# Third stage: three products of ones and the identity behind each of the first eight scores

## The chip, the cores and the metric

The kernel runs on one Trainium2 chip, on 8 cores at once. Each core computes one of eight independent inputs of 512 tokens by 128 features, with all the weights, and no core waits for another. A time is that of the slowest core, in microseconds (us) on the device. TensorE multiplies matrices, VectorE reduces and combines, ScalarE applies functions, GpSimd fills and combines, and SyncE issues the loads. TensorE's clock is granted at one of two levels, 1.2 or 2.4 GHz, which the profile writes as 0.50 and 1.00.

## The reference, cut to what matters

Eight blocks follow one another. Each normalises its input, computes, normalises the result and adds it to x. The change lies in the third block, an attention with eight heads of 16 features for queries and keys and 128 features for values:

```python
x = x + _layernorm(_L0_attn_ref(_layernorm(x), ...))
x = x + _layernorm(_L0_ffn_ref(_layernorm(x), ...))
x = x + _layernorm(_L1_attn_ref(_layernorm(x), ...))      # the third stage
...
def _L1_attn_ref(x, Wq, bq, Wk, bk, Wv, bv, gamma, beta):
    H = 8
    B, S, D = x.shape
    dk = D // H
    mu = jnp.mean(x, axis=-1, keepdims=True)
    var = jnp.mean(jnp.square(x - mu), axis=-1, keepdims=True)
    xn = (x - mu) * jax.lax.rsqrt(var + LN_EPS) * gamma + beta
    q = (xn @ Wq + bq).reshape(B, S, H, dk).transpose(0, 2, 1, 3)
    k = (xn @ Wk + bk).reshape(B, S, H, dk).transpose(0, 2, 1, 3)
    v = (xn @ Wv + bv).reshape(B, S, H, D).transpose(0, 2, 1, 3)
    scores = jnp.einsum('bhsd,bhtd->bhst', q, k) / jnp.sqrt(jnp.asarray(dk, x.dtype))
    p = jax.nn.softmax(scores, axis=-1)
    att = jnp.einsum('bhst,bhtd->bhsd', p, v)
    return att.reshape(S, B, D, H).sum(axis=-1).reshape(B, S, D)
```

## The kernel before

Each stage is written as four lists of instructions, one for each of TensorE, VectorE, ScalarE and GpSimd, and each engine works through its own list in the written order. Semaphores tie them together: an instruction counts its engine's semaphore up, and another engine waits for the count.

The third stage is `stage_l1_attn` (line 1568). TensorE turns the normalised input (line 1668), makes the queries Q and the keys K for all 512 tokens (lines 1670 and 1671), and then goes through four phases p = 0 to 3. A phase has eight scores: `scores(p, t, x)` (line 1673) multiplies 128 queries of tile t with all 512 keys. The two heads of a phase that x names lie in two groups of 32 rows of the array. The query tensor is zeroed for every second head, so that 32 rows carry one head of 16 features. VectorE takes the maximum over each score (line 1650). The scores use three PSUM banks in turn, so score n waits for the maximum of score n - 3 (line 1678).

When a phase's maxima are there, VectorE splits them into bf16 pieces (lines 1641 and 1643), TensorE turns the pieces (`turn_maxima`, line 1695), and ScalarE copies them. In the next phase TensorE writes the same scores once more the other way round, with the maximum taken off (`turned_scores`, line 1682: one bf16 product and one float32 product over 32 rows), and ScalarE takes their exponential (line 1625). So from phase 1 on TensorE works at the scores of phase p and the turned scores of phase p - 1 by turns. The first phase has scores alone. Right behind it stand the products of the values (`pe_rows`, lines 204 to 213, called at line 1715): four tiles, each one product with the summed value weights and one that adds the bias, all over 128 rows. The weighted values (`values`, line 1703) follow in the last two phases and at the end, and eight transposes at line 1742, the mixing of the heads, end TensorE's part.

A float32 product shows in the trace as two matmul instructions with two loads of weights. Before the stage, in the norms between stages, TensorE multiplies ones by the identity 18 times (line 288) while VectorE normalises.

Of the kernel before, what the change touches and what calls it, by code (L numbers as in the profile page):

```python
# [15 lines left out]
P = 128  # L16
# [181 lines left out]
def pe_turn(nc, C, S, src, bank, *name):  # L198
    for t in range(NT):
        last = nc.tensor.transpose(C.ps[:, bank, t * P:(t + 1) * P], src[:, t, :], C.ident[:, :])  # L200
    last.then_inc(*S.PE(*name))


def pe_rows(nc, C, bank, lhs, weights, bias=None):

    for t in range(NT):
        o = C.ps[:, bank, t * P:(t + 1) * P]
        for c in range(len(lhs)):
            last = nc.tensor.matmul(o, lhs[c][:, t * P:(t + 1) * P], weights[c], start=(c == 0),  # L209
                                    stop=(bias is None and c == len(lhs) - 1))  # L210
        if bias is not None:
            last = nc.tensor.matmul(o, C.ident[:, :], bias, start=False, stop=True)
    return last
# [1354 lines left out]
def stage_l1_attn(nc, C, plan, start):  # L1568
# [18 lines left out]
    TURN, VALUES, OUT = 7, 5, 6  # L1587
# [77 lines left out]
    def pe(eng):  # L1665
        eng.wait_ge(*loaded)
        eng.wait_ge(*start)
        pe_turn(nc, C, S, C.y, 7, "hT")
        eng.wait_ge(*A.at("hT"))
        nc.tensor.matmul(C.bank(6), wq, hT[:, :], start=True, stop=True).then_inc(*PE("Q"))  # L1670
        nc.tensor.matmul(C.bank(7), wk, hT[:, :], start=True, stop=True).then_inc(*PE("K"))

        def scores(p, t, x):
            n, g, j = nth(p, t, x), group(p, x), p // 2
            if t == 0:
                eng.wait_ge(*V.at("qm", j))
            if n >= 3:
                eng.wait_ge(*V.at("max", *unit(n - 3)))
            nc.tensor.matmul(C.bank(ahead(n)), qm[rows(g), j, t * P:(t + 1) * P], kT[rows(g), :],
                             start=True, stop=True).then_inc(*PE("A", p, t, x))  # L1680

        def turned_scores(p, s, x):
            n, g, j = nth(p, s, x), group(p, x), p // 2
            if s == 0:
                eng.wait_ge(*A.at("mT", p))
            if n == 0:
                eng.wait_ge(*G.at("less"))
                eng.wait_ge(*A.at("va"))
            if n >= 3:
                eng.wait_ge(*A.at("exp", *unit(n - 3)))  # L1690
            nc.tensor.matmul(C.bank(turned(n)), less[rows(g), :], mT[rows(g), j, :], start=True, stop=False)
            nc.tensor.matmul(C.bank(turned(n)), kT[rows(g), s * P:(s + 1) * P], qm[rows(g), j, :],
                             start=False, stop=True).then_inc(*PE("B", p, s, x))

        def turn_maxima(p):
            eng.wait_ge(*V.at("rest", p, 2))
            for t in range(NT):
                product = nc.tensor.matmul(ps[half(p), TURN, t * P:(t + 1) * P],
                                           upper[:, p // 2, t, group(p, 0):group(p, 0) + 2, :], C.ident_bf[:, :],
                                           start=True, stop=True)  # L1700
            product.then_inc(*PE("mT", p))

        def values(j, s):
            for g in range(4):
                eng.wait_ge(*A.at("exp", 2 * j + g // 2, s, g % 2))
                product = nc.tensor.matmul(ps[rows(g), OUT + j, :], va[:, s, 2 * g + j, :], pr[:, j, g, s, :],
                                           start=(s == 0), stop=(s == NT - 1))
            product.then_inc(*PE("O", j, s))

        eng.wait_ge(*A.at("kT"))  # L1710
        for t in range(NT):
            for x in range(2):
                scores(0, t, x)
        eng.wait_ge(*V.at("bvs"))
        pe_rows(nc, C, VALUES, [hT], [wvs[:, :]], bvs[:, :]).then_inc(*PE("V"))
        for p in range(1, 4):
            for x in range(2):
                scores(p, 0, x)
            turn_maxima(p - 1)
            if p == 3:  # L1720
                values(0, 1)
            for s in range(NT):
                for x in range(2):
                    if s + 1 < NT:
                        scores(p, s + 1, x)
                    turned_scores(p - 1, s, x)
                if p == 3 and s == 1:
                    values(0, 2)
            if p >= 2:
                values(0, 3 * p - 6)  # L1730
        turn_maxima(3)
        for s in range(NT):
            for x in range(2):
                turned_scores(3, s, x)
        values(1, 0)
        values(1, 1)
        values(1, 2)
        values(1, 3)
        eng.wait_ge(*V.at("aoT", 1))
        of_token = aoT[:, :, :].rearrange("p j (r a) -> p a j r", a=GR)  # L1740
        for a in range(GR):
            product = nc.tensor.transpose(mixed[:, a, :], of_token[:, a], C.ident[:, :])
        product.then_inc(*PE("mixed"))

    C.ends["l1attn"] = V.at("y")
    S.close()
    return dict(gpsimd=pool, scalar=act, vector=dve, tensor=pe)


# [981 lines left out]
```

## Time and profile before

| what | value |
|---|---|
| median of 3 runs | 1169.61 us (1167.8 to 1170.83) |
| profiled execution | 1156.7 us |
| span of its slowest core (core 0) | 1154.9 us |
| spans of all cores | 1147.7 to 1154.9 us |
| mean granted clock, core 0 | 0.904 |
| TensorE, VectorE, ScalarE, GpSimd busy | 933.1, 822.5, 648.2, 473.1 us |

The profile shows one execution, which is some 13 us shorter than the median of the runs without a profile. All rows are of that execution, and their times count from the start of a core's span. Every core runs the same program, but each core's clock rises and falls at times of its own, so some rows below are of other cores than the slowest. The third stage lies between 660 and 725 us. A timeline row is a start, a length and a count of merged instructions; the length of a matmul reaches to its modelled end and overlaps the next one's start, so starts are what the distances are taken from.

### The profile page before, as it was taken

To read this page: it belongs to the slowest core of one execution; us is meant where nothing else is said; L and a number is where in the kernel's file an instruction comes from. 1 tells how busy PE (TensorE), PEld (TensorE's weight loads), DVE (VectorE), ACT (ScalarE), POOL (GpSimd) and SP (SyncE) were. 2 spreads that over 40 slices of the span, in tenths; PEclk is the share of its full clock that TensorE was granted. 3 is DMA by queue.
4 is the path that set the end of the run, shared out by engine and by line. 5 is a ranking of instruction groups with operands and counts; after the bars stand their busy time and mean duration, and the time that the engine had idled before them with its cause. 6 is when DMAs were issued, how large, how long until landed. Compare 5 with 4: busy or idle time off the path is not lost. (4 is left out here: it accounts for less than half of the span.)

```text
span 1154.9 us, 20975 instructions; the slowest of 8 cores (1147.7 to 1154.9 us)
## 1 busy us (share of the span) xinstructions
PE 933.1 (81%) x8289; PEld 713.6 (62%) x8289; DVE 822.5 (71%) x1690; ACT 648.2 (56%) x1371; POOL 473.1 (41%) x353
## 2 busy tenths in 40 slices
PE   6897668999999999999998799488868858768643
PEld 4675447687777768777776553367756646536532
DVE  3665377888888888888886453668734786698866
ACT  2542348988978898888877335267754412121131
POOL 2343144665656747737653000335311525384000
PEclk8999779999999999999998968789989988878975
DMA  7000110020020020110000310200004000000000
GB/s 237 2 1 1 42 57 1 2 95 2 2 95 2 26 72 2 58 39 1 2 2 2 111 46 1 71 2 1 2 1 160 1 1 20 1 0 1 1 1 9
DMA packets 4609, 33.85 MB, mean 29 GB/s; under 512 B 416, under 2 KB 1440, under 8 KB 2080
## 3 DMA queue, kind: packets, MB, share of 16 engines
q1 hardware_dynamic: 4512, 32.51, 8.5%
q8 instruction: 67, 1.10, 0.4%
q14 instruction: 30, 0.25, 0.1%
HBM read 32.25 MB, written 0.26 MB: 28 GB/s over the span
## 5 line engine op out<-in xcount | busy, mean ns | idle before, releaser
L1315 PE MATMUL ps<-l0ffn_wqkv_upper,l0ffn_hT 128*96 128x512 f32 (+1 forms) x384 | 134.4, 432 | 23.2 <-ACT l0ffn_pr L911 14.8
L815 POOL TENSOR_TENSOR l0ffn_rq<-l0ffn_rq,l0ffn_r 128x1024 f32<-128x1024 f32 x48 | 115.3, 2402 | 61.3 <-DVE l0ffn_r L1118 61.3
L911 ACT ACTIVATE l0ffn_pr<-ps,l0ffn_negmax,l0ffn_rn 128x96 f32<-128x96 f32 x384 | 126.7, 470 | 14.2 <-DVE l0ffn_negmax L1134 13.7
L828 POOL TENSOR_TENSOR l0ffn_pr<-l0ffn_pr,l0ffn_rec 128x768 f32<-128x768 f32 x48 | 70.6, 1472 | 135.8 <-DVE l0ffn_rec L1143 135.8
L1315 PEld LDWEIGHTS ps<-l0ffn_wqkv_upper,l0ffn_hT 128*96 128x96 f32 (+1 forms) x384 | 61.4, 182 | 45.5 <-ACT l0ffn_pr L911 25.2
L1315 PE MATMUL ps<-l0ffn_wqkv_lower,l0ffn_hT 128*128 128x512 f32 (+1 forms) x192 | 77.3, 403 | 0.0
L1114 DVE TENSOR_TENSOR l0ffn_rq<-ps,l0ffn_tables_scaled 128x1024 f32<-128x1024 f32 x48 | 58.6, 1222 | 21.1 <-ACT l0ffn_squares L890 18.5
L1149 DVE COPY l0ffn_va<-ps 96x512 f32<-96x512 f32 x96 | 63.1, 676 | 10.7 <-PE ps L1315 10.2
L1375 PE MATMUL ps<-ident,l0ffn_pr 128*96 128x128 f32 x384 | 52.5, 281 | 18.8 <-ACT l0ffn_aoT L925 18.8
L957 ACT ACT_TABLE_LOAD x48 | 61.6, 1283 | 0.9
L1100 DVE TENSOR_REDUCE l0ffn_n_or_least<-l0ffn_squares 128x16 f32<-128x1024 f32 x48 | 58.1, 1211 | 4.9 <-ACT l0ffn_squares L890 4.9
L1118 DVE TENSOR_TENSOR l0ffn_r<-ps,l0ffn_tables_scaled 128x512 f32<-128x512 f32 x96 | 61.3, 680 | 0.0
L288 PE MATMUL ps<-ones,ident 128*128 128x128 f32 x288 | 41.7, 314 | 24.3 <-DVE bn_st L235 24.3
L1375 PEld LDWEIGHTS ps<-ident,l0ffn_pr 128*96 128x96 f32 x384 | 42.7, 129 | 28.5 <-ACT l0ffn_aoT L925 23.8
L890 ACT ACTIVATE l0ffn_squares<-ps 128x512 f32<-128x512 f32 x96 | 51.8, 591 | 11.7 <-PE ps L1315 8.9
L230 ACT ACTIVATE bn_ve<-bn_mv,eps 128x4 f32<-128x4 f32 x16 | 4.8, 297 | 95.4 <-DVE bn_mv L239 95.4
L918 ACT ACTIVATE l0ffn_pT<-ps 96x1024 f32<-96x1024 f32 x48 | 49.2, 1025 | 14.4 <-PE ps L1375 14.4
L288 PEld LDWEIGHTS ps<-ones,ident 128*128 128x128 f32 x288 | 40.4, 228 | 25.5 <-issue 25.5
L1131 DVE TENSOR_REDUCE l0ffn_negative<-ps 128x8 f32<-128x768 f32 x48 | 45.8, 955 | 14.3 <-PE ps L1365 13.1
L1388 PEld LDWEIGHTS ps<-l0ffn_pT,l0ffn_va 96*64 96x64 f32 x1536 | 48.6, 139 | 11.4 <-ACT l0ffn_pr L911 4.6
L459 POOL TENSOR_TENSOR l0attn_pr<-l0attn_pr,l0attn_rec 128x512 f32<-128x512 f32 x32 | 33.3, 1042 | 53.6 <-DVE l0attn_rec L542 53.5
L1141 DVE TENSOR_REDUCE l0ffn_sm<-l0ffn_pr 128x8 f32<-128x768 f32 x48 | 45.0, 937 | 13.7 <-ACT l0ffn_pr L911 13.3
(470 smaller groups left out, 2545.6 us busy)
## 6 DMA issues: line engine op xcount, KB each, us to landing
weights<-in_l0ffn_qkv SPq DMA_DIRECT2D x6, 1600.0 KB, 6.8
weights<-in_l0ffn_rest SPq DMA_DIRECT2D x6, 1049.0 KB, 5.2
weights<-in_l2ffn SPq DMA_DIRECT2D x1, 2288.0 KB, 9.2
weights<-in_l3attn SPq DMA_DIRECT2D x1, 2209.0 KB, 15.9
weights<-in_l2attn SPq DMA_DIRECT2D x1, 1990.0 KB, 8.8
weights<-in_l0attn SPq DMA_DIRECT2D x1, 1712.0 KB, 9.9
weights<-in_l1ffn_qkv SPq DMA_DIRECT2D x2, 832.0 KB, 9.9
weights<-in_l1ffn_rest SPq DMA_DIRECT2D x2, 793.0 KB, 11.6
```

The lines of the kernel that those rows point to most:

```text
L288: nc.tensor.matmul(C.ps[:, 0, 0:P], C.ident[:, :], C.ones[:, :], start=True, stop=True)
L815: nc.gpsimd.tensor_tensor(rq[:, u], rq[:, u], r2[:, u % 2], ALU.add).then_inc(*G(i, "rot", u))
L828: nc.gpsimd.tensor_tensor(pr[:, n % 4], pr[:, n % 4], rec[:, n % 4, :].unsqueeze(2).to_broadcast([P, 8, NK]), ALU.mult).then_inc(*G(i, "pr ...
L890: nc.scalar.activation(sq[:, u % 2, hf * 512:(hf + 1) * 512], C.bank(bank["qk"][u] + hf), ACT.Square).then_inc(*A(i, "sq", u, hf))
L911: nc.scalar.activation(pr[:, n % 4, h, :], score(n)[:, h // 4, h % 4, :], ACT.Exp, bias=nm[:, n, h:h + 1], scale=over_query(n)[:, h // 4, ...
L957: nc.scalar.activation(early[:, k:k + 1], C.ones[:, 0:1], function).then_inc(*A(i, "early", k))
L1100: nc.vector.tensor_reduce(n2_or_least[:, x, :, 0], sq[:, x, :].rearrange("p (h e) -> p h e", h=H), AX, ALU.add).then_inc(*V(i, "n2sum", u))
L1114: nc.vector.tensor_tensor(dst, banks, cs.unsqueeze(1).to_broadcast([P, H, E]), ALU.mult).then_inc(*V(i, "cos", u))
L1118: last = nc.vector.tensor_tensor(dst[:, :, a:a + E // 2], banks[:, :, b:b + E // 2], sn[:, a:a + E // 2].unsqueeze(1).to_broadcast([P, H, ...
L1149: nc.vector.tensor_copy(va[0:NK, j, hf * 512:(hf + 1) * 512], C.bank(bank["V"][m], NK)).then_inc(*V(i, "va", m))
L1315: product = nc.tensor.matmul(out, hT[:, part, at:at + n], w[:, col:col + 512], start=(k == 0), stop=(k == 2))
L1375: product = nc.tensor.transpose(ps[0:NK, bank["pT"][n] + h // 4, h % 4 * P:(h % 4 + 1) * P], pr[:, n % 4, h, :], C.ident[:, :])
```

## The change

In the loop of the first phase each score is followed by three products of the 128 by 128 tensor of ones by the 128 by 128 identity, both float32. They write the first 128 columns of PSUM bank 7 (`TURN`), each over the last, and nothing reads what they write; the bank's next use is by `turn_maxima(0)`, which writes it anew. They have no wait and no semaphore.

```diff
         for t in range(NT):
             for x in range(2):
                 scores(0, t, x)
+                for _ in range(3):
+                    nc.tensor.matmul(C.ps[:, TURN, 0:P], C.ident[:, :], C.ones[:, :], start=True, stop=True)
         eng.wait_ge(*V.at("bvs"))
         pe_rows(nc, C, VALUES, [hT], [wvs[:, :]], bvs[:, :]).then_inc(*PE("V"))
```

On TensorE, from the keys on (L1671), the eight scores (L1679) stood in one piece, and now the products (L1715) stand between them:

```order
 L1670 MATMUL ps<-l1attn_hT,weights 128x512
 L1671 MATMUL ps<-l1attn_hT,weights 128x512
-L1679 MATMUL ps<-l1attn_kT,l1attn_qm 128x512 x8
+L1679 MATMUL ps<-l1attn_kT,l1attn_qm 128x512
+L1715 MATMUL ps<-ones,ident 128x128 x3
```

The last two lines stand eight times in a row. No score has another score next to it any more.

On TensorE at the end of the first phase of the changed kernel, from the eighth score to the second phase (the values are L209 and L212, the next scores L1679 x2, the turned maxima L1698):

```order
L1679 MATMUL ps<-l1attn_kT,l1attn_qm 128x512
L1715 MATMUL ps<-ones,ident 128x128 x3
L209 MATMUL ps<-l1attn_wvs,l1attn_hT 128x128
L212 MATMUL ps<-l1attn_bvs,ident 128x128
...
L1679 MATMUL ps<-l1attn_kT,l1attn_qm 128x512 x2
L1698 MATMUL ps<-ident_bf,l1attn_pieces 64x128 x4
```

The last three products stand directly ahead of the eight products of the values, which are of the same shape. Nothing behind them has moved, and no other engine's order is changed.

## Rows read from the trace of the kernel before

**Rows 1.** The page: span, busy time by engine, clock in 40 slices.
```profile
span 1154.9 us, 20975 instructions; the slowest of 8 cores (1147.7 to 1154.9 us)
PE 933.1 (81%) x8289; PEld 713.6 (62%) x8289; DVE 822.5 (71%) x1690; ACT 648.2 (56%) x1371; POOL 473.1 (41%) x353
PEclk8999779999999999999998968789989988878975
```

**Rows 2.** Windows, core 0: stretch, length, PE, PEld, DVE, ACT, POOL busy, PEclk, DMA
```profile
665.00:670.00 5.00, 4.22 (x10) 2.11 (x10) 1.56 (x4) 2.17 (x3) 0.00 (x0) 0.50 0.67 205
670.00:675.00 5.00, 5.00 (x13) 2.19 (x10) 3.61 (x6) 0.00 (x0) 0.00 (x0) 0.50 0.00 0
675.00:680.00 5.00, 5.00 (x19) 3.40 (x18) 0.55 (x3) 0.60 (x1) 0.00 (x0) 0.50 0.00 0
680.00:685.00 5.00, 5.00 (x26) 3.31 (x27) 3.15 (x5) 1.68 (x3) 0.00 (x0) 0.50 0.01 3
685.00:690.00 5.00, 5.00 (x26) 3.05 (x20) 3.04 (x7) 3.39 (x6) 0.00 (x0) 0.81 0.00 0
...
715.00:720.00 5.00, 5.00 (x23) 0.99 (x24) 0.00 (x0) 2.68 (x4) 0.00 (x0) 0.50 0.00 0
```

**Rows 3.** Timeline of TensorE, core 0: start, length, what, count
```profile
666.03 8.44 PE L1679 MATMUL ps<-l1attn_kT,l1attn_qm 32*128 32x512 f32 x16 [0.78 <-ACT l1attn_kT L1613]
674.41 0.80 PE L209 MATMUL ps<-l1attn_wvs,l1attn_hT 128*128 128x128 f32 x2
...
675.42 0.63 PE L209 MATMUL ps<-l1attn_wvs,l1attn_hT 128*128 128x128 f32 x2
...
677.55 0.63 PE L212 MATMUL ps<-l1attn_bvs,ident 128*128 128x128 f32 x2
678.12 2.08 PE L1679 MATMUL ps<-l1attn_kT,l1attn_qm 32*128 32x512 f32 x4
680.13 0.64 PE L1698 MATMUL ps<-ident_bf,l1attn_pieces 128*64 128x128 bf16 x4
...
722.90 1.16 PE L1742 MATMUL ps<-ident,l1attn_aoT 128*128 128x128 f32 x8 [0.82 <-DVE l1attn_aoT L1656]
```

**Rows 4.** VectorE's maxima: count, min/median/max ns; its waits: us, times, longest
```profile
L1650 DVE TENSOR_REDUCE l1attn_pieces<-ps x32: 679/692/693, 668.2 to 706.1; 128x1 f32<-128x512 f32 x32
...
DVE l1attn_pieces L1650 <- PE ps L1679: 17.6, 12, 4.6
```

**Rows 5.** Windows of core 1, columns as in rows 2
```profile
666.00:674.00 8.00, 7.22 (x14) 2.72 (x13) 4.04 (x7) 2.17 (x3) 0.00 (x0) 0.50 0.72 265
...
678.00:682.00 4.00, 4.00 (x21) 3.02 (x21) 0.49 (x1) 0.74 (x2) 0.00 (x0) 0.73 0.00 0
...
714.00:721.00 7.00, 7.00 (x28) 1.52 (x30) 0.00 (x0) 3.19 (x5) 0.00 (x0) 0.50 0.00 0
```

**Rows 6.** Windows of core 2, columns as in rows 2
```profile
666.00:674.00 8.00, 7.22 (x17) 2.95 (x15) 4.25 (x7) 2.17 (x3) 0.00 (x0) 0.71 0.81 307
...
714.00:721.00 7.00, 5.09 (x41) 1.91 (x40) 1.72 (x3) 2.48 (x4) 0.00 (x0) 1.00 0.00 0
```

**Rows 7.** Timeline of TensorE, core 1
```profile
680.35 1.13 PE L1679 MATMUL ps<-l1attn_kT,l1attn_qm 32*128 32x512 f32 x4
...
722.96 1.16 PE L1742 MATMUL ps<-ident,l1attn_aoT 128*128 128x128 f32 x8 [0.82 <-DVE l1attn_aoT L1656]
```

**Rows 8.** Timeline of TensorE, core 2
```profile
680.31 1.72 PE L1679 MATMUL ps<-l1attn_kT,l1attn_qm 32*128 32x512 f32 x4
...
718.74 1.16 PE L1742 MATMUL ps<-ident,l1attn_aoT 128*128 128x128 f32 x8 [0.81 <-DVE l1attn_aoT L1656]
```

**Rows 9.** Timeline of TensorE, core 0, two stretches at the fast clock
```profile
654.41 4.26 PE L288 MATMUL ps<-ones,ident 128*128 128x128 f32 x36 [0.93 <-DVE bn_st L235]
...
697.86 1.13 PE L1679 MATMUL ps<-l1attn_kT,l1attn_qm 32*128 32x512 f32 x4
698.92 0.41 PE L1698 MATMUL ps<-ident_bf,l1attn_pieces 128*64 128x128 bf16 x4
```

## The prediction

> **What bounds the kernel now.** I read the page first, for the span and the engines' shares. The profiled execution took 1156.7 us, of which the slowest core's span is 1154.9; the median of the runs shown is 1169.6, 12.9 above it. I work out a difference against the profiled execution and add it to the median. TensorE is busy 81% of the span, VectorE 71%, and the page says that the granted clock is no constant [rows 1]. So the second view is a table of windows over the third stage, TensorE's busy time beside its granted clock. From 665 to 685 us the clock stands at 0.50, which is the 1.2 GHz level, and TensorE is busy 5.00 of every 5.00 us from 670 on; at 685 to 690 the clock is 0.81 in the mean, so it rises in there, and at 715 to 720 it is 0.50 again [rows 2].
>
> The third view, TensorE's timeline, says what it did. The first phase is the eight scores from 666.03 to 674.41 us: 16 products over 32 rows, two instructions for each score, 8.4 us. Then come the 16 products of the values, over 128 rows, until the next scores start at 678.12 [rows 3]. Four score products, two scores on two groups of rows, take only 2.01 us (678.12 to 680.13) at the slow clock: two scores run side by side in the array. The fourth view is VectorE: each maximum over a score takes 692 ns, and it waited 17.6 us in the stage for TensorE's scores [rows 4]. So TensorE at the slow clock sets the pace of this phase. What is put into its queue there is late work for everyone.
>
> **The change, part by part.** It removes and moves nothing. It adds 24 products of 128 by 128 over 128 rows; the trace shows two instructions for each such float32 product, so 48. Three products (six instructions) stand behind each score. They wait for nothing, write a bank that nobody reads before it is written anew, and signal nobody.
>
> *Price of the six instructions.* The value products have the same shape and run at the same clock: from 675.42 to 677.55 us ten start, so 0.213 us each. The 16 of them with the change from 32 rows to 128 and back take 3.71 us (674.41 to 678.12) [rows 3], so 3.71 - 16 x 0.213 = 0.30 us belongs to the change of rows. Six with their change cost 6 x 0.213 + 0.30 = 1.58 us.
>
> *Price of a score that stands alone.* Today a pair shares 2.01 us between two 128-row pieces [rows 3]. Both scores of the pair started together and used different rows, so one alone takes as long as the pair. In the changed kernel each score stands between 128-row products and has nothing beside it: 2.01 us.
>
> *Sum of the phase at the slow clock.* A score with its products is 2.01 + 1.58 = 3.59 us. Behind the eighth score the six instructions join the sixteen of the values without a change of rows: 3.71 + 6 x 0.213 = 4.99 us. From the first score to the first score of the next phase: 7 x 3.59 + 2.01 + 4.99 = 32.1 us, against 678.12 - 666.03 = 12.1 us now [rows 3]. That is +20.0 us. About 10.2 of it (48 x 0.213) is the products themselves, the rest the lost pairing and the changes of rows. VectorE hides nothing of it: it already waits, and its 0.69 us per score lies inside 3.59. The wait of a score for the maximum three before it, which costs a little now, is gone, and that is inside the 12.1.
>
> The bounds of this term: if the changes of rows cost nothing and the products slid in beside the scores, it is 10.2; if every modelled duration (1.06 to 1.22 us for a score instruction) had to end before the next began it would be some 28. I take 20.0, from the rows of the same shapes at the same clock.
>
> A rule bears on this. TensorEngine Tiling (Array Packing), section Key Properties, in the Trainium skill, says that a change of tiling mode drains TensorE, where a change of tile alone does not. The 0.30 us that the row shows for one change and its way back agrees. Eight blocks pay it where one did; without it the phase would gain 7 x 0.30 = 2.1 us less, 17.9 for 20.0.
>
> *Does the clock stay slow?* The phase begins at the slow clock on seven of eight cores: core 1 shows 0.50 from 666 to 674, and core 2 is the only one above it, 0.71 [rows 5, 6]. Nothing is added ahead of the first score, so this stays. In the phase itself 32-row products at a TensorE without a pause did not raise it; on core 0 even 16 products over 128 rows in a row did not, the clock staying 0.50 through 680 to 685 [rows 2]. On core 1 it rose right at the end of that run, 0.73 over 678 to 682 [rows 5]. The new products are runs of 1.3 us, each followed by a 2 us score on a quarter of the rows, weaker than the run that failed on core 0. So I take 0.50 for the whole phase.
>
> *What comes back.* At the end stands a run of 22 products over 128 rows, 4.7 us, where 16 stood. I expect the clock to rise during it or at its end on nearly every core, as it did on core 1. What that is worth: from the second phase's first score to the mixing of the heads core 0 takes 722.90 - 678.12 = 44.8 us [rows 3], core 1 722.96 - 680.35 = 42.6 [rows 7], both with a slow clock in the last values (0.50 from 715 to 720 and from 714 to 721) [rows 2, 5]. So 2.2 us come back. Core 2 had no slow clock there (1.00) and took 718.74 - 680.31 = 38.4 us [rows 6, 8]; but five of the eight cores read like core 1 there, and the slowest core counts. I take 2.2, with 6.4 and 0 as ends.
>
> *Everything behind.* Vector, scalar and DMA work waits and shifts with the stage. No load in the queue is due there: the next two stages' weights are asked for at the ends of earlier stages or at this one's end, a stage before they are used.
>
> Sum: 20.0 - 2.2 = +17.8 us: 1156.7 + 17.8 = 1174.5 for a profiled execution, 1187.4 us for the median.
>
> **The rivals.**
> 1. *The clock does not come up earlier behind the phase.* Nothing is given back: 1169.6 + 20.0 = 1189.6. For it: on core 0 the rise came in 685 to 690, over 7 us behind the value products [rows 2, 3]. Against it: the run is 1.3 us longer.
> 2. *The new products lift the clock inside the phase.* A first score with its products at the slow clock, 3.59 us, then the rest fast. Prices there: a score pair between 128-row pieces 698.92 - 697.86 = 1.06 us, and one 128-row product 4.26 / 36 = 0.118 us [rows 9]. Seven scores 7.4, six blocks of 6 x 0.118 + 0.15 = 0.86, 5.2, the joined run 22 x 0.118 + 0.15 = 2.75: with 3.59, 18.9 us for the 12.1 now. That is +6.8, less 2.2: 1174.2. For it: the phase has 128-row work where it had none. Against it: the rows above, where more of it in a row did not do so on core 0.
> TensorE: Matmul & The Clock Gate, section "What's actually happening", in the Trainium skill, says that the clock is set by how busy TensorE has been lately. By that alone a TensorE busy 5.00 of 5.00 us would be at the fast level already; the trace differs, 0.50 for 15 us [rows 2].
> 3. *The other side: not slower.* As 2, and the slow clock in the last values is gone too on every core, because the whole stage lies otherwise: 6.8 - 6.4 = +0.4, 1170.0, no change. It decides when the rise comes within the first score or two; core 2, which enters the phase partly fast (0.71), is near it [rows 6]. But the slowest core would need it, and seven enter slow.
> 4. *The products run beside the scores in the array.* Then only their own time is added, 10.2 - 2.2 = 8.0: 1177.6. Against it: the value products began only when the score's instructions had run out, at 674.41 [rows 3].
>
> **How the numbers follow.** The forecast has 0.70, rival 1 0.12, rival 2 0.08, rival 3 0.04, rival 4 0.06. The predicted time is 1187.4. Its own range, with some 3 us of luck of the clock in the later stages and the spread of the runs (1167.8 to 1170.8), is 1182 to 1191. The range reaches from rival 4, 1177, to 1193, rival 1 with that luck against it; rivals 2 and 3 and a little of the tails are left out. A difference of 0.3%, 3.5 us, is about what a measurement can tell. Slower by more than that: the forecast, rivals 1 and 4 and most of 2, 0.94. Within: the rest of 2 and most of 3, 0.05. Faster: 0.01.
>
> **What would show it.** In the changed profile's timeline the scores of the first phase start 3.6 us apart on most cores, with a granted clock of 0.50 throughout; the first score to the next phase's first is near 32 us; no two scores of the phase overlap; the clock stands at 1.00 a few us behind the value products on most cores, and from there to the mixing takes 38 to 43 us. Starts 1.9 us apart with a clock of 1.00 would show rival 2, and starts some 2.3 us apart at 0.50 ((8.4 + 10.2) / 8) rival 4. If the phase takes 32 us and the time still does not rise by 13 us or more, something behind the stage gave it back, and I have no row for that.

## The result, and the profile after

The changed kernel takes 1189.24 us in the median of six runs, against 1168.99 for six runs of the kernel before. The ratio, over the runs named below, is 1.0178, with a 95% interval of 1.0131 to 1.0226: 15 to 26 us slower, and 20.3 by the two medians. The forecast was +17.8 and 1187.4 us.

The page of the changed kernel, its head, to compare with [rows 1]:

```profile
span 1188.1 us, 21071 instructions; the slowest of 8 cores (1165.0 to 1188.1 us)
PE 968.4 (82%) x8337; PEld 735.2 (62%) x8337; DVE 823.3 (69%) x1690; ACT 648.6 (55%) x1371; POOL 473.7 (40%) x353
```

There are 48 more matmul instructions, as counted, and 35 us more of busy TensorE; the other engines' work is the same. The span cannot be compared directly. The table of cores of the same profile:

```profile
core 0: 1172.5 us, clock 0.899
...
core 5: 1188.1 us, clock 0.881
```

Cores 4 to 7 show a lower clock in the stages behind this one and end some 16 us later for it, as some cores do in most runs of either kernel (which is also why the profile of before lies under the median of its runs), and in slow runs, such as the two of 1230.86 and 1254.1 us, by much more, so that the ratio takes the fast runs alone. I compare core 0, which has none of that, 1154.9 with 1172.5: +17.6 us.

TensorE's timeline on core 0 of the changed kernel, to compare with [rows 3]; columns are start, length, what, count:

```profile
669.66 2.07 PE L1679 MATMUL ps<-l1attn_kT,l1attn_qm 32*128 32x512 f32 x2 [0.78 <-ACT l1attn_kT L1613]
671.66 1.65 PE L1715 MATMUL ps<-ones,ident 128*128 128x128 f32 x6
673.24 2.07 PE L1679 MATMUL ps<-l1attn_kT,l1attn_qm 32*128 32x512 f32 x2
...
698.16 0.64 PE L209 MATMUL ps<-l1attn_wvs,l1attn_hT 128*128 128x128 f32 x2
...
701.42 1.13 PE L1679 MATMUL ps<-l1attn_kT,l1attn_qm 32*128 32x512 f32 x4
...
744.03 1.16 PE L1744 MATMUL ps<-ident,l1attn_aoT 128*128 128x128 f32 x8 [0.82 <-DVE l1attn_aoT L1656]
```

A score lasts 2.00 us (669.66 to 671.66), its six product instructions 1.58 (to 673.24), so the scores start 3.58 us apart. Before, the whole phase had its eight scores in 8.4 us. From the first score to the second phase's first score it is now 31.76 us for 12.09: +19.67. From there to the mixing of the heads it is 42.61 us for 44.78: -2.17. These two make +17.5 of core 0's +17.6. The rest cancels, and as the forecast did not work it out that is luck: the stage begins 3.6 us later on this core, and what lies behind the mixing is 3.5 us shorter. The other 2.7 us of the 20.3 between the medians are not explained.

Windows on core 0 of the changed kernel, to compare with [rows 2] (stretch, length, busy time of PE, PEld, DVE, ACT and POOL, granted clock):

```profile
670.00:680.00 10.00, 10.00 (x23) 5.05 (x23) 2.08 (x3) 1.11 (x2) 0.00 (x0) 0.50 0.32 132
680.00:690.00 10.00, 10.00 (x23) 4.82 (x22) 1.71 (x3) 0.00 (x0) 0.00 (x0) 0.50 0.01 2
690.00:700.00 10.00, 10.00 (x31) 6.55 (x31) 2.10 (x5) 0.00 (x0) 0.00 (x0) 0.50 0.00 0
700.00:705.00 5.00, 5.00 (x32) 3.22 (x32) 2.09 (x4) 1.34 (x3) 0.00 (x0) 0.90 0.00 0
...
735.00:742.00 7.00, 7.00 (x30) 1.80 (x30) 0.00 (x0) 3.28 (x5) 0.00 (x0) 0.50 0.00 0
```

The clock stays at 0.50 through the phase with TensorE never idle, rises at 701 us, just ahead of the end of the value products, and is at 0.50 again in the last values.

### The profile page after: what moved, and what is told of

Its sections match the earlier page's. It is cut to its first block and busy times, and to the rows that moved or that the text cites. A ratio compares the mean times of both kernels' runs of the same rounds, so it can differ in the third digit from the quotient of the medians.

```text
span 1188.1 us, 21071 instructions; the slowest of 8 cores (1165.0 to 1188.1 us)
## 1 busy us (share of the span) xinstructions
PE 968.4 (82%) x8337; PEld 735.2 (62%) x8337; DVE 823.3 (69%) x1690; ACT 648.6 (55%) x1371; POOL 473.7 (40%) x353
## 5 line engine op out<-in xcount | busy, mean ns | idle before, releaser
L1114 DVE TENSOR_TENSOR l0ffn_rq<-ps,l0ffn_tables_scaled 128x1024 f32<-128x1024 f32 x48 | 58.7, 1222 | 21.2 <-ACT l0ffn_squares L890 18.5
L1149 DVE COPY l0ffn_va<-ps 96x512 f32<-96x512 f32 x96 | 63.1, 676 | 10.7 <-PE ps L1315 10.2
L918 ACT ACTIVATE l0ffn_pT<-ps 96x1024 f32<-96x1024 f32 x48 | 49.2, 1026 | 14.5 <-PE ps L1375 14.5
L459 POOL TENSOR_TENSOR l0attn_pr<-l0attn_pr,l0attn_rec 128x512 f32<-128x512 f32 x32 | 33.3, 1039 | 55.7 <-DVE l0attn_rec L542 55.6
L1343 PE MATMUL ps<-ident,l0ffn_rq 128*128 128x128 f32 x384 | 49.0, 276 | 7.8 <-POOL l0ffn_rq L815 6.9
```

The lines of the kernel that those rows point to most:

```text
L1114: nc.vector.tensor_tensor(dst, banks, cs.unsqueeze(1).to_broadcast([P, H, E]), ALU.mult).then_inc(*V(i, "cos", u))
L1149: nc.vector.tensor_copy(va[0:NK, j, hf * 512:(hf + 1) * 512], C.bank(bank["V"][m], NK)).then_inc(*V(i, "va", m))
```

## The experiments

The theory at the start: the price is the products' own time at the slow clock and the lost pairing of the scores, and a little comes back because the longer run of 128-row products at the end brings the clock up earlier. The rivals: a fixed price for each product, or time in the queue whatever the rows; and a different role of the clock. Most kernels below were run once, and the runs of before beside them reach from 1154.69 to 1173.35 us, with two longer ones. So the argument goes by distances inside the stage, and the times are given beside them. All distances are from timelines, the first from the first score to the second phase's first score ("stretch"), the second from there to the mixing ("way"), as the median of the eight cores with the lowest and highest. The cut diffs that take out or alter the three products compare with the changed kernel, that of all 24 products with the run just before it, the others with the kernel before, and the last one with both edits.

| kernel | stretch, us | way, us | both, us |
|---|---|---|---|
| before | 12.1 (11.1-12.1) | 43.7 (38.4-44.9) | 55.7 |
| the change | 31.7 (28.2-31.8) | 42.6 (37.9-42.6) | 74.3 |
| six products behind each pair | 17.2 (12.2-17.3) | 39.4 (37.8-40.9) | 55.1 |
| one product behind each score | 24.9 (24.8-24.9) | 42.6 (42.6-42.6) | 67.5 |
| products over 32 idle rows | 14.2 (7.5-14.2) | 42.6 (37.9-42.6) | 56.8 |
| three products at the end alone | 13.4 (13.4-13.4) | 38.2 (38.1-41.2) | 51.6 |
| 24 products at the end | 17.9 (14.5-18.5) | 37.9 (37.8-42.6) | 55.7 |
| score-shaped products on idle rows | 9.8 (7.5-10.4) | 37.9 (37.9-42.6) | 47.7 |
| products ahead of the phase alone | 9.9 (9.1-10.3) | 43.6 (41.5-44.7) | 53.8 |
| these, and the change | 17.1 (17.1-17.1) | 37.9 (37.8-42.6) | 55.0 |
| these, and score-shaped products | 7.5 (7.5-7.5) | 37.9 (37.9-42.6) | 45.4 |
| the same, and the tail | 7.5 (7.5-7.5) | 37.9 (37.8-37.9) | 45.4 |

### The same 24 products, but the pairs left together

```diff
         for t in range(NT):
             for x in range(2):
                 scores(0, t, x)
-                for _ in range(3):
-                    nc.tensor.matmul(C.ps[:, TURN, 0:P], C.ident[:, :], C.ones[:, :], start=True, stop=True)
+            for _ in range(6):
+                nc.tensor.matmul(C.ps[:, TURN, 0:P], C.ident[:, :], C.ones[:, :], start=True, stop=True)
```

> The same 24 products, but six behind every second score, so that the two scores of a pair stand next to each other again. Theory (the pairing is lost): a pair with its products at the 0.50 clock takes 2.01 + 12 x 0.213 + 0.30 = 4.87 us, and the stretch from the first score to the second phase's first score 3 x 4.87 + 2.01 + 3.71 + 12 x 0.213 = 22.9 us, 8.8 less than the 31.7 of the changed kernel; less still if the longer runs of 128-row products raise the clock inside the phase. Rival (each product costs the same wherever it stands, 19.7 / 24 = 0.82 us): 31.7 us again.

Measured: 1168.35 us, beside 1170.37 for a run of before on the same chip. TensorE's timeline on core 0 of this kernel:

```profile
667.36 2.08 PE L1679 MATMUL ps<-l1attn_kT,l1attn_qm 32*128 32x512 f32 x4 [0.78 <-ACT l1attn_kT L1613]
669.36 2.93 PE L1715 MATMUL ps<-ones,ident 128*128 128x128 f32 x12
672.22 2.08 PE L1679 MATMUL ps<-l1attn_kT,l1attn_qm 32*128 32x512 f32 x4
...
678.73 1.60 PE L1715 MATMUL ps<-ones,ident 128*128 128x128 f32 x12
...
684.64 1.13 PE L1679 MATMUL ps<-l1attn_kT,l1attn_qm 32*128 32x512 f32 x4
```

Two scores together take 2.00 us, as one alone does in the change, and a pair with its products 672.22 - 667.36 = 4.86 us, as worked out. The rival, a fixed price for each product, falls. But the stretch is 17.3 on this core and not 22.9, because the clock rises inside the phase: the twelve instructions that took 2.86 us at first take 1.53 to the next score from 678.73 on. So the same number of the same products in longer runs lifted the clock, on all six cores that entered slow, which in threes they did not.

### One product behind each score

```diff
                 scores(0, t, x)
-                for _ in range(3):
-                    nc.tensor.matmul(C.ps[:, TURN, 0:P], C.ident[:, :], C.ones[:, :], start=True, stop=True)
+                nc.tensor.matmul(C.ps[:, TURN, 0:P], C.ident[:, :], C.ones[:, :], start=True, stop=True)
```

> One product behind each score in place of three, 8 in all. Theory: the score keeps its own 2.01 us and its change of rows, so a score with its product takes 2.01 + 2 x 0.213 + 0.30 = 2.74 us at 0.50 and the stretch 7 x 2.74 + 2.01 + 3.71 + 2 x 0.213 = 25.3 us, +13.2 over before: two thirds of the cost with a third of the products. Rival (a fixed price for each product): 12.1 + 8 x 0.82 = 18.7 us.

Measured: 1182.63 us against 1170.37. The stretch is 24.9 us on every core, and the timeline of core 0 shows how:

```profile
668.84 2.07 PE L1679 MATMUL ps<-l1attn_kT,l1attn_qm 32*128 32x512 f32 x2 [0.78 <-ACT l1attn_kT L1613]
670.84 0.80 PE L1714 MATMUL ps<-ones,ident 128*128 128x128 f32 x2
671.56 2.07 PE L1679 MATMUL ps<-l1attn_kT,l1attn_qm 32*128 32x512 f32 x2
...
693.75 1.13 PE L1679 MATMUL ps<-l1attn_kT,l1attn_qm 32*128 32x512 f32 x4
```

2.72 us from score to score, 2.74 worked out. A third of the products costs 12.8 of 19.7 us. Without the products' own 16 x 0.213 = 3.4 us that leaves 9.4 us for the lost pairing and the changes of rows: about half of the change's price, and the first product between two scores pays all of it.

### Products over rows that the phase does not use

```diff
-                    nc.tensor.matmul(C.ps[:, TURN, 0:P], C.ident[:, :], C.ones[:, :], start=True, stop=True)
+                    nc.tensor.matmul(C.ps[:, TURN, 0:P], C.ident[rows(2), :], C.ones[rows(2), :], start=True, stop=True)
```

> Three products behind each score as in the change, but over 32 rows of the array that no score of this phase uses; their result differs and is still read by nobody. Theory (rows in conflict are what costs): they run beside the scores; six instructions of 0.213 us in order let a score start every 1.3 us, so the stretch is 8 x 1.28 + 3.7 = some 14 us, +2, at 0.50. Rival (the time of the products in TensorE's queue is what costs, whatever their rows): the 48 instructions add at least 10.2 us, 22.3 or more.

Measured: 1172.53 us against 1170.37. Core 0 needs 14.26 us (667.61 to 681.87 on its timeline), as worked out: products on other rows run beside the scores, and time in the queue alone is not the price. Two cores did much better. The timeline of core 5, and then its windows:

```profile
670.71 0.69 PE L1679 MATMUL ps<-l1attn_kT,l1attn_qm 32*128 32x512 f32 x1 [0.78 <-ACT l1attn_kT L1613]
...
678.24 1.13 PE L1679 MATMUL ps<-l1attn_kT,l1attn_qm 32*128 32x512 f32 x4
```

```profile
670.00:678.00 8.00, 7.29 (x79) 7.18 (x80) 5.59 (x11) 2.14 (x3) 0.00 (x0) 1.00 0.54 218
```

7.53 us: these two cores were at the fast clock when the phase began, and kept it. On core 2 of before the clock was up too and fell within the phase [rows 6]. I had not expected that, and the runs below on the clock at the entry follow from it.

### Three products behind the eighth score alone

```diff
                 scores(0, t, x)
-                for _ in range(3):
-                    nc.tensor.matmul(C.ps[:, TURN, 0:P], C.ident[:, :], C.ones[:, :], start=True, stop=True)
+        for _ in range(3):
+            nc.tensor.matmul(C.ps[:, TURN, 0:P], C.ident[:, :], C.ones[:, :], start=True, stop=True)
```

> Three products behind the eighth score alone. Theory (the longer run of 128-row products at the end of the phase is what brings the clock up earlier): the stretch takes 12.1 + 6 x 0.213 = 13.4 us, up to 0.5 less where the clock rises inside the run, the clock stands at 1.00 at or just behind the run's end on most cores, and from there to the mixing it takes 42.6 us or less where before had 44.8: in all some 1 us less than before. Rival (the products spread over the phase had prepared the rise): the clock rises 5 to 9 us behind the run as before, 44.8 us, in all 1.3 us more.

Measured: 1164.35 us against 1170.37. The timeline and a window of core 0:

```profile
666.32 8.44 PE L1679 MATMUL ps<-l1attn_kT,l1attn_qm 32*128 32x512 f32 x16 [0.78 <-ACT l1attn_kT L1613]
674.69 1.65 PE L1715 MATMUL ps<-ones,ident 128*128 128x128 f32 x6
...
679.68 1.49 PE L1679 MATMUL ps<-l1attn_kT,l1attn_qm 32*128 32x512 f32 x4
...
717.89 1.16 PE L1744 MATMUL ps<-ident,l1attn_aoT 128*128 128x128 f32 x8 [0.81 <-DVE l1attn_aoT L1656]
```

```profile
680.00:684.00 4.00, 4.00 (x25) 1.87 (x23) 2.46 (x4) 1.50 (x4) 0.00 (x0) 0.94 0.02 4
```

13.4 us, and the clock is up less than 1 us behind the run, where on core 0 of before it was 7 us and more. It is so on all eight cores here; in before it came within some 1 us of the run's end on cores 1 and 2 alone, and 5 us and more behind it on the six others. So it is the longer run at the end that brings the clock up, and the rival, that the products spread over the phase prepare it, falls. The way is 38.2 us on six cores: on these the slow clock in the last values is gone too, as it was on three cores of before.

### All 24 products behind the eighth score

```diff
-        for _ in range(3):
+        for _ in range(24):
             nc.tensor.matmul(C.ps[:, TURN, 0:P], C.ident[:, :], C.ones[:, :], start=True, stop=True)
```

> The same 24 products over 128 rows, all behind the eighth score. Theory (what costs is lost pairing and changes of rows, and the products' own time at whichever clock stands): the scores keep 8.4 us; the run of 64 instructions raises the clock inside itself, so some 20 of them take 0.213 us and the rest 0.112 us: 8.4 + 0.3 + 4.3 + 4.9 = some 18 us for the stretch, and 38 to 42.6 us to the mixing: +0 to +2 us over before where the change costs 17.6. Rival (each product costs 0.82 us): 31.7 us.

Measured: 1161.93 us, beside a median of 1170.91 for nine runs of before. The timeline of core 0:

```profile
667.54 8.45 PE L1679 MATMUL ps<-l1attn_kT,l1attn_qm 32*128 32x512 f32 x16 [0.78 <-ACT l1attn_kT L1613]
675.91 8.42 PE L1715 MATMUL ps<-ones,ident 128*128 128x128 f32 x48
684.17 0.39 PE L209 MATMUL ps<-l1attn_wvs,l1attn_hT 128*128 128x128 f32 x2
...
686.05 1.13 PE L1679 MATMUL ps<-l1attn_kT,l1attn_qm 32*128 32x512 f32 x4
```

18.5 us on this core, 18 worked out. By the medians of the cores the 24 products add 18.6 us to both distances between the scores and nothing behind them (55.7 us, as before). Single cores differ: core 0, with a slow clock in the last values, takes 61.1 for 56.9. The time is no gain by itself, as the lowest of the nine runs of before is 1157.74.

### Score-shaped products on the idle rows

```diff
+        def idle_rows(t):
+            for g in (2, 3):
+                nc.tensor.matmul(C.bank(turned(g - 2)), qm[rows(g), 0, t * P:(t + 1) * P], kT[rows(g), :],
+                                 start=True, stop=True)
...
             for x in range(2):
                 scores(0, t, x)
+            idle_rows(t)
```

> No products of ones. Behind every pair of scores two more products of the scores' own shape stand on the two groups of 32 rows that the first phase leaves idle, into two banks that nothing reads before they are written anew. Theory (rows in conflict cost, rows beside one another do not; what the array's idle rows do counts for the clock): all four products of a round run at once, the stretch takes some 12 to 13 us at 0.50, and the clock comes up inside the phase on most cores, so that it takes 9 to 11 us and the way to the mixing 38 to 42.6 us: at the mixing 4 to 9 us earlier, counted from the first score, than the 56.9 of before. Rival (only unbroken products over all 128 rows raise the clock): 0.50 throughout, 12 to 13 us and 42.6 to 44.8 us, no gain.

Measured: 1164.09 us against a median of 1170.91. The stretch is 9.8 us, the way 37.9, the clock 0.50 in most of the phase and 0.85 in the window of core 0 at its end, where its value products begin. On cores 1, 2, 4 and 6 it rises ahead of them; windows of core 4, then its first value product:

```profile
666.30:673.00 6.70, 6.70 (x28) 3.59 (x32) 3.27 (x5) 1.45 (x2) 0.00 (x0) 0.50 0.29 90
673.00:674.00 1.00, 1.00 (x10) 0.18 (x3) 0.78 (x2) 0.00 (x0) 0.00 (x0) 0.76 0.00 0
```

```profile
674.12 0.49 PE L209 MATMUL ps<-l1attn_wvs,l1attn_hT 128*128 128x128 f32 x2
```

Up to there the phase has no product over 128 rows. That only unbroken 128-row products raise the clock is refuted: four products over 32 rows side by side did.

### Products ahead of the phase, where TensorE waits

`twice` is true in the norms ahead of this stage alone.

```diff
-            for _ in range(KEEP_AWAKE):
+            for _ in range(26 if twice else KEEP_AWAKE):
...
         pe_turn(nc, C, S, C.y, 7, "hT")
+        for _ in range(4):
+            nc.tensor.matmul(C.ps[:, VALUES, 0:P], C.ident[:, :], C.ones[:, :], start=True, stop=True)
...
         nc.tensor.matmul(C.bank(7), wk, hT[:, :], start=True, stop=True).then_inc(*PE("K"))
+        for _ in range(4):
+            nc.tensor.matmul(C.ps[:, VALUES, 0:P], C.ident[:, :], C.ones[:, :], start=True, stop=True)
```

> The products of ones stand ahead of the phase only, where TensorE waits: 26 in place of 18 in the norms ahead of this stage, 4 behind the turning of the input and 4 behind the keys. Theory (the clock falls at the entry because TensorE pauses there, and does not hold on 32-row scores alone): the entry is at 1.00 on all cores, the clock falls inside the first phase as it did on core 2 before, whose stretch was 11.1 us against 12.1, and the rest is as before: a gain of 1 to 2 us. Rival (a clock that is up at the first score stays up): the stretch takes some 7.5 us on every core and the whole is 7 us shorter.

Measured: 1168.08 us against 1170.91. Every core enters fast, and the clock falls inside the phase, as on core 0:

```profile
666.00:670.00 4.00, 4.00 (x14) 1.54 (x10) 3.20 (x6) 0.97 (x2) 0.00 (x0) 1.00 0.77 242
670.00:676.00 6.00, 6.00 (x22) 4.29 (x22) 2.31 (x5) 0.58 (x1) 0.00 (x0) 0.54 0.00 0
```

The two distances together are 1.9 us shorter, which is the theory's 1 to 2. The scores alone, over half the rows, did not hold the clock.

### The change from a fast entry

The last edit and the change together.

> The change as it is, with the products of ones ahead of the phase of the run with the entry alone, so that every core enters the phase at 1.00. Theory (the change's mix does not hold the clock either): it falls inside the phase some 3 us behind the first score, as on core 3 of the changed kernel, and the stretch is 26 to 29 us: no more than 3 to 5 us of the 19.7 are won. Rival (the slow entry alone makes the change dear, and from a fast entry its products hold the clock): scores 1.92 us apart throughout and a stretch of 8 x 1.06 + 7 x 0.86 + 2.75 = 17.3 us.

Measured: 1170.56 us in the profiled run and 1252.76 in the other, beside a median of 1167.27 for the runs of before. The timeline of core 0, and its window over the phase:

```profile
667.92 1.12 PE L1683 MATMUL ps<-l1attn_kT,l1attn_qm 32*128 32x512 f32 x2
668.97 0.94 PE L1719 MATMUL ps<-ones,ident 128*128 128x128 f32 x6
669.83 1.12 PE L1683 MATMUL ps<-l1attn_kT,l1attn_qm 32*128 32x512 f32 x2
...
685.03 1.13 PE L1683 MATMUL ps<-l1attn_kT,l1attn_qm 32*128 32x512 f32 x4
```

```profile
668.00:683.00 15.00, 15.00 (x63) 8.09 (x64) 5.36 (x8) 1.33 (x2) 0.00 (x0) 1.00 0.29 94
```

My theory falls for this entry, and the rival's number holds: 17.1 us on all eight cores, the scores 1.91 us apart at 1.00 throughout, for the 17.3 worked out. The change's mix, which did not lift a slow clock, held a fast one here. The two distances are 55.0 us, no longer than before, and 1.2 us more than with the products ahead of the phase alone. What makes the change dear is the slow clock under its phase.

That a clock at 1.00 at the first score is enough is not shown, and the changed kernel speaks against it. Its cores 3, 5 and 7 were at 1.00 at their first score too, and all three fell 2.1 to 3.3 us behind it; windows of core 3, then of core 7:

```profile
669.70:673.00 3.30, 3.30 (x13) 1.66 (x14) 0.92 (x2) 1.46 (x2) 0.00 (x0) 1.00 0.97 362
673.00:695.00 22.00, 22.00 (x53) 11.63 (x52) 4.90 (x9) 0.00 (x0) 0.00 (x0) 0.50 0.08 32
```

```profile
669.50:671.50 2.00, 2.00 (x9) 1.12 (x9) 0.69 (x1) 1.44 (x2) 0.00 (x0) 1.00 0.98 364
672.00:695.00 23.00, 23.00 (x51) 11.40 (x50) 4.32 (x7) 0.00 (x0) 0.00 (x0) 0.50 0.07 28
```

Two things differ in this run: TensorE does not pause ahead of the first score (0.78 us for the keys there), and the clock had been at 1.00 for 13 us and more before it, where on those three cores it was 1.3 to 6.9 us. Which of them counts was not tried. The pause alone does not bring a fall under every mix: behind the same 0.78 us, cores 5 and 6 of the run over idle rows and cores 1 and 3 of the run with pairs kept 1.00 through the phase.

### Both edits, and the tail

The products ahead of the phase with the score-shaped products on idle rows:

> Both of the last two edits: products of ones where TensorE waits ahead of the phase, and the products on the idle rows beside the scores. Theory: the clock is up at the first score and held through the phase, the stretch takes some 7.5 us on nearly every core (as on the two cores of the run with 32-row products that entered fast), the way to the mixing 37.9 to 41 us: 45.4 to 48.5 us from the first score to the mixing for 56.9 before, and the time some 9 to 11 us under that of before. Rival (rows beside the scores do not hold the clock): as the run with the entry alone, 1 to 2 us.

Measured: 1162.25 us in the median of four runs against 1170.91 for nine of before. Every core's stretch is 7.5 us; the timeline of core 0:

```profile
667.63 0.70 PE L1683 MATMUL ps<-l1attn_kT,l1attn_qm 32*128 32x512 f32 x2
...
675.15 1.13 PE L1683 MATMUL ps<-l1attn_kT,l1attn_qm 32*128 32x512 f32 x4
```

Run again, with more runs of both kernels:

> Both edits once more, for an interval of the time and beside the run with the tail. Theory: 7.5 us for the stretch on every core again, and 8 to 10 us under before. Rival (the gain of the earlier comparison was the luck of its runs): within 3 us of before.

The ratio to before is 0.9971 (0.9921 to 1.0021), from 1160.95 us in the median for 1167.27. The stretch was 7.5 us again on all cores, but neither the 8 to 10 us nor no gain at all is shown by this interval. In the same comparison ran the kernel that does the like at the other end of the stage:

```diff
         for s in range(NT):
             for x in range(2):
                 turned_scores(3, s, x)
+            for g in (0, 1):
+                nc.tensor.matmul(C.bank(g), qm[rows(g), 0, s * P:(s + 1) * P], kT[rows(g), :], start=True, stop=True)
```

> The run with both edits (products of ones where TensorE waits ahead of the phase, products on idle rows beside the first phase's scores), and besides, in the last phase, behind every two turned scores two products of the scores' shape on the two row groups that these leave idle, into two banks that are free by then. Theory (the clock falls ahead of the last values because there too only half of the rows work): no core shows a slow clock ahead of the mixing, the way from the second phase's first score to the mixing is 37.9 us on all eight cores, and the slowest core is some 3 us earlier than with both edits alone, some 11 to 13 us under before. Rival (the added products delay the turned scores, which set the pace there): 39 to 42 us on all cores, and no gain over both edits alone.

Measured: ratio 0.9952 (0.9902 to 1.0001), 1161.43 us in the median of 13 runs. In its profile the way is 37.9 us on all eight cores and the clock of core 0 up to the mixing 1.00:

```profile
700.00:712.50 12.50, 11.00 (x87) 4.63 (x87) 1.38 (x2) 7.10 (x12) 0.00 (x0) 1.00 0.00 1
```

That agrees with the theory that the fall ahead of the last values is of the same kind as the one in the first phase, but does not show it: with both edits alone seven of eight cores took this way too, in the second of their two profiles. Nor did the 3 us beside both edits alone come, 1161.43 for 1160.95 in the medians. The span of the slowest core is 1144.7 us in this profile, 10.2 under that of before. The medians show 5.8 and the lowest times 8.3 (1146.41 for 1154.69), and the interval just reaches no change.

## Why the prediction was right, and where it was not

- *The price of the phase at the slow clock.* 32.1 us worked out, 31.76 measured on core 0. A score alone at 2.01 us and its products at 1.58 came out at 2.00 and 1.58. The 0.3 us missing are the end: the clock rose ahead of the last value products and not behind them. The runs with pairs and with one product show the parts: a pair costs what a single score costs, and a third of the products two thirds of the price.
- *The clock stays slow in the phase.* Right on the five cores that entered slow. Three were at 1.00 at their first score (seven at 0.50 were expected), fell inside the phase and needed 28.2 to 29.9 us. Core 5, the slowest of the profile, is one of them (29.87 us); what makes it the slowest lies behind the stage.
- *Why it stays slow.* Here the step was too simple. I argued from the strength of the mix alone, and gave the case that it brings the clock up 12 in 100 in all (rivals 2 and 3). The mix did not lift a slow clock, but it held a fast one on eight of eight cores in the run from a fast entry, and on none of the three in the changed kernel. The price worked out for a fast phase was right (17.1 us, and the same prices give 17.3), but what I named as the thing that decides, a rise within the first score or two, came nowhere. What holds a fast clock under this mix, beside 1.00 at the first score, stays open.
- *What comes back.* 2.17 us on core 0 for 2.2, and 1.1 by the medians of the cores, by a clock that comes up at the end of the longer run, 701 us. Three products at that place alone show that the run there is enough. The slow clock in the last values was expected on most cores and was there on seven of eight.
- *Rival 4* (products beside the scores) is excluded for products over 128 rows by the starts 3.58 us apart; products on other rows do just that, 14.2 us.
- *The rule of the drain.* TensorEngine Tiling (Array Packing), section Key Properties, in the Trainium skill, gives a change of tiling mode as a drain of TensorE. The 0.30 us for a change and its way back, taken from before, returned in the seven blocks that stand between two scores (1.58 us for six instructions of 0.213).
- *The rule of the busy engine.* TensorE: Matmul & The Clock Gate, section "What's actually happening", in the Trainium skill, ties the clock to how busy TensorE has been. The trace differs: with a TensorE busy 10.00 of 10.00 us at 0.50 for 30 us the busy time of the profile is not what counts here, and score-shaped products on idle rows, which add nothing to that busy time, raised the clock.

## What to carry to other kernels

Products that are to keep TensorE's clock up belong where TensorE waits or on rows that its work leaves idle; put between two products on different row groups they take these apart, and that cost here nearly as much as the products themselves (9.4 of 19.7 us). Look at the clock ahead of a phase and not only inside it: the same mix held a clock that had been fast for 13 us and did not lift a slow one, and by the medians of the cores 24 products cost 18.6 us between the scores and nothing in one piece behind them. A product's price is read from the stretch between two others of the same shapes at the same clock, which gave 3.59 us for 3.58.

## What the hardware showed that I had not expected

- The same mix of scores and 128-row products stayed at 0.50 through the phase from a slow entry (31.7 us) and at 1.00 for the whole phase where products left TensorE no pause ahead of it (17.1 us). Three cores that were at 1.00 at the first score, behind a pause, fell after 2.1 to 3.3 us.
- Four products over 32 rows side by side lifted the clock as 128-row products did, two did not hold it: with the idle rows filled the phase took 9.8 us from a mostly slow entry and 7.5 from a fast one.
- TensorE's busy share in the profile says nothing of this: it is 10.00 of 10.00 us at 0.50.
